# Other slots for the first two cross-attention tiles inside the last four self-attention pairs of a decoder layer

### What is the reference?

```python
def reference(x, ctx_1024, mask, ...):
    # self-attention: k and v through a latent of 32, heads of 8
    scores = einsum('bhqd,bhkd->bhqk', qh, k_rec) / sqrt(d) * exp(-0.01 * abs(t[:, None] - t[None, :]))
    x = x + (softmax(scores) @ v_rec) @ W_o
    # cross-attention: the context is key and value
    q = layernorm(x) @ W.T + b
    logits = einsum('bqd,bmd->bqm', q, memories) + (1.0 - mask) * -1e6
    x = x + softmax(logits) @ memories
    # feed-forward, every operand quantized in blocks of 16
    h = silu(fp4_linear(layernorm(x), w_gate)) * fp4_linear(layernorm(x), w_up)
    return x + fp4_linear(h, w_down)
```

### What was edited?

Three tables change and nothing else. The rows of the first four tiles move from slots 0, 1, 4, 9 to 1, 4, 8, 14; the steps of tile 0 from slots 2 through 10 to slots 3 through 13; those of tile 1 from slots 11 through 22 to slots 15 through 25. The logits of tile 0 stood in 12, 13, 15, 16, 18, 19, 21, 23, 24, 26, 27, 29, 31 and stand in 15, 16, 17, 19, 20, 21, 23, 24, 25, 27, 28, 29, 31.

```diff
         def early_rows(s):
-            return {0: 0, 1: 1, 4: 2, 9: 3}.get(s)
+            return {1: 0, 4: 1, 8: 2, 14: 3}.get(s)
 
         def early_step(s):
-            return {2: (0, 1), 3: (0, 2), 5: (0, 4), 7: (0, 5), 8: (0, 6), 10: (0, 7),
-                    11: (1, 1), 13: (1, 2), 15: (1, 4), 18: (1, 5), 20: (1, 6), 22: (1, 7)}.get(s)
+            return {3: (0, 1), 6: (0, 2), 7: (0, 4), 9: (0, 5), 12: (0, 6), 13: (0, 7),
+                    15: (1, 1), 18: (1, 2), 19: (1, 4), 21: (1, 5), 24: (1, 6), 25: (1, 7)}.get(s)
 
         def early_logits(s):
-            c = -(-12 * (s - 12) // 19)
-            return c if s >= 12 and c < NC and 12 + 19 * c // 12 == s else None
+            c = -(-12 * (s - 15) // 16)
+            return c if s >= 15 and c < NC and 15 + 16 * c // 12 == s else None
```

### What did one profiled run look like?

The page is one execution under the profiler, slowest core; times in us unless marked ns, Lnnn a source line. Parts: engine busy times, 40 slices in busy tenths (PEclk is TensorE's granted clock), DMA queues, the critical chain, the costliest instruction groups (busy, mean ns, idle before and its releaser), DMA issues.

```text
span 512.6 us, 9426 instructions
## 1 busy us (share of the span) xinstructions
PE 476.9 (93%) x3224; PEld 314.6 (61%) x3224; DVE 357.8 (70%) x858; ACT 330.7 (65%) x659; POOL 227.8 (44%) x420
## 2 busy tenths in 40 slices
PE   7449898999999999997998999999999999999997
PEld 6205433333333333333446999999999999899995
DVE  6799988888888887851447346776666676764354
ACT  4645776778787877787767583837556473838521
POOL 6830156777886878666683423231322423210000
PEclk9858999999999999999999999999999999999999
DMA  8987310016002500003269834334351534310000
GB/s 237 300 283 152 75 23 4 1 45 145 2 2 60 127 5 2 2 2 124 69 174 311 258 95 129 119 96 126 99 164 58 165 94 121 103 45 1 6 6 6
DMA packets 27955, 49.19 MB, mean 96 GB/s; under 512 B 4140, under 2 KB 15860, under 8 KB 27332
## 3 DMA queue, kind: packets, MB, share of 16 engines
q1 hardware_dynamic: 27156, 47.87, 33.1%
q0 software_dynamic: 224, 0.54, 0.4%
q10 hardware_dynamic: 528, 0.18, 0.2%
HBM read 43.67 MB, written 4.72 MB: 94 GB/s over the span
## 4 chain that ended last, share of the span: by engine, by line
PE 72%; DVE 16%; ACT 8%; issue 3%; DMA 1%; POOL 1%; DVEq 0%; POOLq 0%; ACTq 0%
PE banks L986 49%; PE banks L1095 12%; DVE banks L813 8%; PE banks L1241 8%; ACT probs L678 4%; ACT logits L689 1%; DMA x_sb<-in_x 1%; DVE logits L889 1%; PE banks L1149 1%; DVE probs L802 1%; DVE operand_parts L806 1%; ACT operand_parts L610 0%; PE banks L1294 0%; ACT operand_parts L606 0%; DVE row_max L813 0%
## 5 line engine op out<-in xcount | busy, mean ns | idle before, releaser
L678 ACT ACTIVATE probs<-banks 128x512 f32<-128x512 f32 x288 | 155.8, 602 | 47.8 <-PE banks L986 45.0
L813 DVE CUSTOM_DVE_ANT_0 banks<-banks,decay 128x1024 f32<-128x1024 f32 x128 | 154.1, 1247 | 22.4 <-PE banks L986 22.3
L986 PE MATMUL banks<-operands 112*128 112x512 bf16 (+4 forms) x736 | 145.9, 331 | 22.3 <-DMA operands<-query_parts 12.9
L986 PEld LDWEIGHTS banks<-operands 115*128 115x128 bf16 (+1 forms) x736 | 56.7, 98 | 133.5 <-ACT probs L678 59.6
L986 PEld LDWEIGHTS banks<-mem,pT 128*128 128x128 f32 (+1 forms) x816 | 105.6, 191 | 7.8 <-ACT pT L699 0.2
L986 PE MATMUL banks<-mem,pT 128*128 128x128 f32 (+1 forms) x816 | 109.5, 276 | 0.0
L699 ACT ACTIVATE pT<-banks 128x512 f32<-128x512 f32 (+1 forms) x104 | 60.4, 580 | 54.5 <-PE banks L1241 54.5
L889 DVE CUSTOM_DVE_ANT_0 logits<-banks,mring 128x512 f32<-128x512 f32 (+1 forms) x85 | 56.0, 668 | 40.1 <-PE banks L986 29.0
L1095 PE MATMUL banks<-probs,v_ext 128*32 128x512 f32 x512 | 68.2, 604 | 1.3 <-ACT probs L678 0.5
L517 POOL TENSOR_TENSOR rstd<-mv,half_neg 128x1 f32<-128x1 f32 x16 | 8.8, 550 | 130.3 <-DVE mv L930 79.5
L530 POOL TENSOR_SCALAR mring<-mring 128x1024 f32<-128x1024 int32 (+1 forms) x46 | 43.9, 954 | 45.5 <-DMA mring<-in_mask_BxSxS_ik 43.5
(11 more groups left out here) (168 smaller groups left out, 497.5 us busy)
## 6 DMA issues: line engine op xcount, KB each, us to landing
mring<-in_mask_BxSxS_ik SPq DMA_DIRECT2D x39, 512.0 KB, 3.6
operands<-key_parts SPq DMA_DIRECT2D x24, 192.0 KB
operands<-query_parts SPq DMA_DIRECT2D x21, 192.0 KB
key_parts<-operand_parts SPq DMA_DIRECT2D x10, 256.0 KB, 3.3
mem<-in_ctx SPq DMA_DIRECT2D x3, 832.0 KB, 9.1
mask<-in_mask_BxSxS_ik SPq DMA_DIRECT2D x9, 256.0 KB, 2.8
pT<-in_mask_BxSxS_ik SPq DMA_DIRECT2D x9, 256.0 KB, 3.1
query_parts<-operand_parts SPq DMA_DIRECT2D x4, 384.0 KB, 4.7
```

The lines of the kernel that those rows point to most:

```text
L678: act.activation(probs[:, to, :], PS[:, u % 3, :], ACT.Exp).then_inc(s_p, 1)
L813: dve.tensor_tensor_reduce(out=rows, in0=rows, in1=decay[:, off:off + S], scale=1.0, scalar=-3.0e38, op0=ALU.mult, op1=ALU.max, accum_out= ...
L986: return pe.matmul(o, a, b, start=start, stop=stop, skip_group_check=alone)
```

### How long did it take before?

| | |
|---|---|
| median of 3 runs | 515.6 us (515.0 to 515.95) |
| the profiled execution | 514.47 us, span 512.6 us |
| busy: TensorE, VectorE, ScalarE, GpSimd | 93%, 70%, 65%, 44% |
| one earlier pair, from PV to PV (230.04 to 235.51 us) | 5.47 us; TensorE busy 4.75, ScalarE 4.62 |
| one exp of 128 x 512 | 602 ns |
| merging one diagonal piece on GpSimd (L544 and L548) | 292 + 456 ns |
| step (0, 2): its matmul starts, its variance is ready | 241.07 us, 242.68 us |
| the last oT of self-attention is taken from | 268.86 us |

### Did it help?

Change in run time: +0.64%.

| | before | after |
|---|---|---|
| median of 6 runs | 516.01 us (515.0 to 516.37) | 519.05 us (518.5 to 520.25) |
| the profiled execution, its span | 514.47 us, 512.6 us | 520.25 us, 518.4 us |
| mean granted clock of TensorE over the span | 0.980 | 0.974 |

The kernel became slower: ratio 1.0064, 95% interval 1.0054 to 1.0075, that is 3.3 us (2.8 to 3.9); the two medians lie 3.0 us apart.

A forecast was written before the change was run, and what follows sets the result against it. Two limits alternate: the attention chain, on which TensorE idles, in slots 0 to 11, then TensorE's own work where the logits run. The sum -1.8 + 1.1 + 0.3 = -0.4 us gave 515.2 us, within 513.9 to 516.8 us.

The forecast's parts named there:

- The wait of pair 29: PV behind slot 12: a new TensorE stall of 1.1 us, as GpSimd has tile 0's rstd ahead of pair 29.
- the term against it: Six slots at ScalarE's 0.6 us with one turnT, 3.9 us, or about 5 with a PV between, against about 6.1 us.
- The clock: TensorE in the changed stretch: no term for its clock; busy time was to stay and only idle time to move.
- Tile 1 and the logits: Tile 1's step 2, slot 13 to 18, against PV behind slot 21: three logits hide most, 0.3 us stall left.
- packing them costs nothing by itself: Where the logits run: denser logits add no time, since that stretch is TensorE's own work anyway.
- The gain: TensorE's waits for turnT, L844's and L856's tiles vanish, a scores matmul fills part of the oT wait: 1.8 us removed.
- strongest way to the other side: Part without logits: GpSimd's stall starves ScalarE too, 1.1 us become 3 us, time 517.1 us; chance of slower overall 0.28.

The follow-up runs named there:

- a second kernel: The changed kernel with step 5 of tile 1 at slot 22 instead of 21, GpSimd's order as changed; 519.83 us, ratio 1.0078 to the kernel before.

### Why was the prediction wrong, point by point?

The forecast was 0.4 us less than before, within 513.9 to 516.8 us; measured were 519.05 us, 3.3 us more by the ratio (2.8 to 3.9) and 4.04 us more in the profiled stretch between two takes of oT. The main cause is the order of GpSimd's program. It holds the rstd of tile 0 (one over the standard deviation of its rows) ahead of all merges of pair 29, and the change delivers that rstd's input at slot 6 instead of 3. The PV matmuls of pair 29, which need the second merge, then waited 1.97 us, and behind that wait the granted clock of TensorE fell to 0.55 for 3.76 us. With the changed slots kept, and that rstd and two mask pieces moved back in GpSimd's program behind work that was ready, the stretch fell from 35.54 to 32.06 us and the ratio from 1.0064 to 1.0019. No run moved the rstd alone; by estimate one of the mask pieces, which stands between the first two merges, is 0.8 of the 1.8 us by which the second merge then came earlier.

**The wait of pair 29, forecast 1.1 us.** The mechanism was right, and the chain too: forecast 6.1 us from the matmul of tile 0's step 2 to the second merge, measured 6.2 us. Wrong was the term against it, TensorE's own way to that PV. It was put at about 5 us, with every slot at ScalarE's 0.6 us; TensorE was there after 4.4 us (243.47 to 247.87 us). It was not held to ScalarE's pace: it had finished the scores up to slot 12 while ScalarE's exps ran on until 248.76 us, and a slot's scores behind other matmuls add only about 0.2 us. The wait was 1.97 us, and taking it away apart from the clock is worth 1.8 us.

**The clock, forecast as nothing.** This was left out altogether, and it is nearly as large as the wait. Before the change the clock was 1.00 in the whole stretch, and the sum took that for given while adding an idle time. TensorE had been idle from 247.87 to 249.84 us, and from about 250.2 us its clock was 0.50, that is 1.2 instead of 2.4 GHz, until about 253.5 us. With 16 transposes that nobody reads put into the wait, the PV began just as late, but the clock stayed at 1.00, PV took 1.07 instead of 1.65 us, and the stretch lost 1.65 us. The page "TensorE: Matmul & The Clock Gate" of the Trainium skill, section "What's actually happening", says that a gate lets TensorE's clock through in full or in part by how busy the engine has been of late. By that rule filling the wait should hold the clock, and the trace agrees (1.00 against 0.55).

**Tile 1 and the logits, forecast 0.3 us.** This step failed both in size and in place. The forecast set tile 1's step 2, moved from slot 13 to 18, against the PV behind slot 21, and took packing the logits to cost nothing. It looked for a PV wait in pair 30; there was none. Instead TensorE waits 0.95 us at slot 21 for the norm of tile 1 and 0.28 us for a bank behind it, and the last PV waits 0.16 us longer than before (0.49 against 0.33 us): 1.4 us. From step 2 to step 5, over variance, rstd and norm, tile 1 had five slots and now has three. The delay is seen on VectorE: step 2 at slot 18 stands behind the mask of a chunk of logits, step 4 has moved to the very next slot (before, one slot and one mask of 0.69 us stood between them), VectorE stands idle 0.67 us until GpSimd has the rstd, and the next mask is behind it in its program. Moving step 5 back by a slot didn't help: in the kernel with both rstd moved back on GpSimd the stretch was 31.92 us with it and 31.83 us without it, and the wait stood at the logits, 1.54 us. With tile 0 back in its old slots and only tile 1 and the logits moved, the stretch was 2.24 us longer than before: 1.22 us at slot 21, 0.15 us at the last PV and 0.58 us in slots 11 to 14, which in that kernel hold only scores and PV, together 1.95 of the 2.24 us. So "packing them costs nothing by itself" isn't borne out for the logits together with tile 1; no run moved the logits alone.

**The gain, forecast 1.8 us.** About half of it came. Four waits of TensorE, 2.35 us together, were to lose 1.8 us; in the kernel after they are 1.48 us, 0.87 us less. The wait for turnT (0.53 us) is gone, that for the tile of L844 fell from 0.46 to 0.24 us, and the first one for oT from 0.96 to 0.74 us. The wait of step 5 of tile 0 for its norm, which was to vanish, rose from 0.40 to 0.50 us. The forecast gave it two to three slots more, but the way from step 2 to step 5 of tile 0 got shorter, from four slots to three: the whole chain moved, and this part of it became tighter. That the kernel with all changed slots and GpSimd's order altered is 1.68 us shorter in the stretch than the one with tile 0 in its old slots (32.06 against 33.74 us) doesn't show a gain of 1.8 us: 0.58 us of it are the waits in slots 11 to 14 that only the latter has.

Together, from the waits of the two kernels: -0.87 (the four waits) + 1.97 (the wait for the merges) + 1.39 (slot 21 and the last PV) = 2.49 us, and the other 1.55 of the 4.04 us are TensorE's longer work behind the fall of the clock, which the transposes put at 1.65 us. Forecast was -1.8 + 1.1 + 0.3 + 0 = -0.4 us. Every term was off to the same side. The forecast's strongest way to the other side, a longer stall of GpSimd that makes 517.1 us, named the right engine, but thought of ScalarE starving and not of TensorE's clock.

The same page of the Trainium skill, "TensorE: Matmul & The Clock Gate", also says, under "Architectural detail", that GpSimd keeps strict order. The trace agrees with it: the exp that the select of pair 29 needed had ended at about 243.9 us (the second of four that ran from 242.79 to 245.03 us), and the select stood behind the rstd until 245.83 us. With the rstd behind it, the same select began 5.1 us behind the first landmark, the take of oT, instead of 6.7 us.

What stays open: the profiled stretch gives 4.04 us and the times 3.3 us (2.8 to 3.9). The profiled execution was the slowest of the six (520.25 us). The mean clock of the six timed executions was between 0.972 and 0.977, and the two with 0.977 were the fastest (518.5 and 518.94 us), so the fall may differ from one execution to the next; two profiles, of two kernels with this wait, show it (0.55 over 3.76 us, 0.57 over 3.00 us), and no run looked at more of them.

### What carries over to other kernels?

When work is moved to other slots, check every engine's program and not only the slot table: a wait in strict order (here one rstd of 0.57 us) holds whatever stands behind it, so move it behind work that is ready, or leave its input early. Where a new wait of about 2 us would fall on a TensorE that idles already, ask for the clock as well: it cost nearly as much here as the wait (1.65 and 1.83 us), and transposes in the wait gave it back. When a chain of small steps is spread, count the slots of each link and not only the place of the whole: from the matmul ahead of the variance to the transpose of the norm both tiles had fewer slots than before (three instead of four and five), and TensorE waited longer there (0.50 instead of 0.40 us, and 0.95 us where it hadn't waited).

### What did the runs show of the hardware?

- After 1.97 us without a matmul (and 1.96 us in a second kernel), with some idle time ahead of it, the granted clock of TensorE fell to half within half a microsecond of the next matmul, and stayed there until about 253.5 us, through 3.3 us of gapless work. Waits of 0.96 and 1.54 us in other kernels of this study, and one of 1.55 us later in the second, brought no fall.
- At the low clock the eight PV matmuls took 1.65 us and 1.44 us instead of 1.07 us.
